# Maxima turned behind the weighing and sent from ScalarE's queue, with a new prologue

## What was changed

The maxima of the next unit are turned right behind the weighing, ahead of shifted scores 2, in every step but the first. VectorE copies the rows in place of ScalarE, and ScalarE's queue issues their transfer between its third and fourth exponent in place of SyncE's queue (the rows of units 0 and 1 excepted, which keep the old copy and queue). In the prologue the two halves of x come through two queues, the first unit's queries are turned, split and sent apart from the others, two fills of the keys' rows move from GpSimd to VectorE, the gates are read later, and there are 13 filler matmuls for 24 ahead of the first scores, 3 for 4 behind each, and 2 at three places of the first step. The query transfers wait for the high and the low part separately, and the first chunk of the feed-forward part is loaded in two halves.

```diff
--- before.py
+++ after.py
@@ -62,7 +62,7 @@
 XSLOTS = 5
 EPS = 1e-5
 PSLOTS = 10
-WARMUP, BUSY = 24, 4
+WARMUP, BUSY, SPARE = 13, 3, 2
 RSCALE = 1.0 / float(D) ** 0.5
 
 
@@ -321,12 +326,12 @@
 
                 b, k = divmod(u, UNITS)
                 c, j = divmod(k, 2)
-                sp.wait_ge(qt_lo_done, 2 * b + c + 1)
                 if u >= QSLOTS:
                     waited(sp, sp_passed)
                     sp.wait_ge(t_done, 2 * PAIRS * (u - QSLOTS + 1))
-                waited(sp, sp_passed)
-                for part in range(2):
+                for part, done in enumerate((qt_hi_done, qt_lo_done)):
+                    waited(sp, sp_passed)
+                    sp.wait_ge(done, 2 * b + c + 1)
                     rows = qt_parts[c][:, part, j, :].bitcast(F32)
                     for r in range(2):
                         at = r * 2 * D + part
@@ -355,20 +360,22 @@
             def pass_first_high(k):
 
                 c, j = divmod(k, 2)
-                sp.wait_ge(qt_hi_done, c + 1)
+                if k:
+                    sp.wait_ge(qt_hi_done, c + 1)
+                else:
+                    sp.wait_ge(first_hi, 1)
                 for r in range(2):
                     at = r * 2 * D
                     sp.dma_start(q_st[k][at:at + 2 * D - 1:2, :, :].bitcast(F32),
                                  qt_parts[c][:, 0, j, :].bitcast(F32)).then_inc(q_in[k], 16)
 
-            for t in range(ST):
-                sp.dma_start(x_ring[0][:, t, :], x_view[0, :, t, :]).then_inc(x_first[t], 16)
-            sp.dma_start(gates[:, 0:1], g_xattn.partition_broadcast(P)).then_inc(gates_in, 16)
-            sp.dma_start(gates[:, 1:2], g_ffn.partition_broadcast(P)).then_inc(gates_in, 16)
+            sp.dma_start(x_ring[0][:, 0, :], x_view[0, :, 0, :]).then_inc(x_first[0], 16)
+            load_x(1)
             sp.wait_ge(filled, 1)
             for n in range(QSLOTS):
                 sp.dma_start(q_st[n][ZROW:SROWS, :, :].bitcast(F32), o_sb[0:UH * S // P, 0:P]).then_inc(q_zeroed[n], 16)
-            load_x(1)
+            sp.dma_start(gates[:, 0:1], g_xattn.partition_broadcast(P)).then_inc(gates_in, 16)
+            sp.dma_start(gates[:, 1:2], g_ffn.partition_broadcast(P)).then_inc(gates_in, 16)
             for k in range(UNITS):
                 pass_first_high(k)
             load_v(0)
@@ -385,7 +392,7 @@
                 norming = not last and b is not NORMS
                 if u + 4 < ALL:
                     pass_q(u + 4)
-                if turned_early(u) < ALL:
+                if u == 0:
                     place_maxima(turned_early(u))
                 if k == 0 and b >= 2:
                     store_x1(b - 2)
@@ -397,12 +404,14 @@
                 if k == 3 and norming:
                     sp.wait_ge(keys_done, 2 * (b + 2))
                     load_k(b + 2)
-                if b is NORMS and k == 2:
-
-                    for v in (ALL - 4, ALL - 3):
-                        sp.wait_ge(q_in[v % QSLOTS], 64 * (v // QSLOTS + 1))
+                if b is NORMS and k >= 2:
+
+                    if k == 2:
+                        for v in (ALL - 4, ALL - 3):
+                            sp.wait_ge(q_in[v % QSLOTS], 64 * (v // QSLOTS + 1))
                         waited(sp, sp_passed)
-                    sp.dma_start(c_ln[:, :, :], x1c_view[0]).then_inc(c_in, 16)
+                    half = slice(2 * (k - 2), 2 * (k - 2) + 2)
+                    sp.dma_start(c_ln[:, half, :], x1c_view[0, :, half, :]).then_inc(c_first[k - 2], 16)
                 for kind, n in weight_moves(b, k):
                     if kind == "load":
                         load_weights(n)
@@ -572,9 +581,6 @@
                 pool.tensor_tensor(rstd[:, t:t + 1], var_eps[:, t:t + 1], minus_half[:, t:t + 1], ALU.pow).then_inc(first_rstd, 1)
             keys_for(0, 0)
             keys_for(0, 1)
-            for h in range(2):
-                fill_ones(2 + h, keys[1][h])
-            pool.wait_ge(filled, 6)
             norm_batch(1, True)
             split_maxima(0)
             pool.wait_ge(tanh_done, 1)
@@ -613,10 +619,12 @@
                     step(b, k, False, False)
 
             def norm_chunk(c, reused):
-                pool.wait_ge(c_in, 16 * (c + 1))
                 if reused:
+                    pool.wait_ge(c_in, 16 * c)
                     pool.wait_ge(c_turned, 2 * c)
                 else:
+                    for h in range(2):
+                        pool.wait_ge(c_first[h], 16)
                     pool.wait_ge(qt_turned, 2 * B)
                     for v in (ALL - 2, ALL - 1):
                         pool.wait_ge(q_in[v % QSLOTS], 64 * (v // QSLOTS + 1))
@@ -710,16 +718,24 @@
                 dve.tensor_reduce(low_table[:, at:at + 1], w_sb[:, piece(n)].bitcast(U16)[:, ::2], AX.X,
                                   ALU.max).then_inc(low_maxed, 1)
 
-            def first_low(c, src):
-
-                dve.wait_ge(qt_hi_done, c + 1)
-                dve.tensor_tensor(qt_parts[c][:, 1, :, :], src[:, :].rearrange("p (j s) -> p j s", j=2),
-                                  qt_parts[c][:, 0, :, :].bitcast(F32), ALU.subtract).then_inc(qt_lo_done, 1)
+            def first_low(c, halves, src, needed, done):
+
+                dve.wait_ge(*needed)
+                dve.tensor_tensor(qt_parts[c][:, 1, halves, :], src.rearrange("p (j s) -> p j s", s=S),
+                                  qt_parts[c][:, 0, halves, :].bitcast(F32), ALU.subtract).then_inc(done, 1)
+
+            def copy_maxima(u):
+
+                dve.wait_ge(m_turned, u + 1)
+                dve.wait_ge(m_in[u % 2], 16 * (u // 2))
+                dve.tensor_copy(m_rows[u % 2][:, :], tr_ps[0:2 * UH * ST, 0:P]).then_inc(m_copied, 1)
 
             for h in range(2):
 
                 dve.memset(v_aug[h][:, :, :, D + 1:VW], 0.0).then_inc(v_padded, 1)
                 dve.memset(v_aug[h][:, :, :, D:D + 1], 1.0).then_inc(v_padded, 1)
+            for h in range(2):
+                dve.memset(keys[1][h][ZROW:DROWS, :, :].bitcast(F32), 1.0).then_inc(ones_set, 1)
             for t in range(ST):
                 dve.wait_ge(x_first[t], 16)
                 tile_moments(x_ring[0], t, t, t)
@@ -729,10 +745,11 @@
                 waited(dve, dve_passed)
                 dve.tensor_scalar(by_depth(x_norm[:, t, :]), by_head(x_ring[0][:, t, :]), moments[:, t, 0:1],
                                   rstd[:, t:t + 1], ALU.subtract, ALU.mult).then_inc(x_normed, 1)
-            first_low(0, tr_ps)
-            first_low(1, o_ps)
-            for t in range(ST):
-                batch_moments(1, t, t == 0)
+            batch_moments(1, 0, True)
+            first_low(0, slice(0, 1), tr_ps[:, 0:S], (first_hi, 1), first_lo)
+            first_low(0, slice(1, 2), o_ps[:, 0:S], (qt_hi_done, 1), qt_lo_done)
+            first_low(1, slice(0, 2), t_ps[1][:, :], (qt_hi_done, 2), qt_lo_done)
+            batch_moments(1, 1, False)
             for u in range(HEAD):
                 for t in range(PAIRS):
                     maxima(u, t)
@@ -752,11 +769,10 @@
                     dve.wait_ge(low_maxed, WPIECES - SUMMED)
                     waited(dve, dve_passed)
                     dve.tensor_reduce(low_col[:, :], low_table[:, :], AX.X, ALU.max).then_inc(flag_step, 1)
+                if started and turned_early(u) < ALL:
+                    copy_maxima(turned_early(u))
                 for v, t in scored[0:2]:
                     maxima(v, t)
-                if first and k == 0:
-                    for t in range(ST):
-                        batch_moments(2, t, t == 0)
                 if started:
                     invert(u - 1)
                     if k == 1 and b >= 2:
@@ -765,6 +781,9 @@
                     divide(u - 1, (k - 1) % UNITS, 1)
                 for v, t in scored[2:]:
                     maxima(v, t)
+                if first and k == 0:
+                    for t in range(ST):
+                        batch_moments(2, t, t == 0)
 
             for k in range(UNITS):
                 step(0, k, True, False)
@@ -772,8 +791,11 @@
                 for k in range(UNITS):
                     step(b, k, False, False)
 
-            def chunk_moments(c, t):
-                dve.wait_ge(c_in, 16 * (c + 1))
+            def chunk_moments(c, t, first):
+                if first:
+                    dve.wait_ge(c_first[t // 2], 16)
+                else:
+                    dve.wait_ge(c_in, 16 * c)
                 if t == 0:
                     dve.wait_ge(x_normed, ST * B)
                 tile_moments(c_ln, t, ST * B + CT * c + t, t)
@@ -812,7 +834,7 @@
                 for i in range(IT):
                     hidden(c, i)
                     if not last and 3 <= i < 3 + CT:
-                        chunk_moments(c + 1, i - 3)
+                        chunk_moments(c + 1, i - 3, False)
                 if not last:
                     rows_low(c + 1, 0, 1)
                     rows_low(c + 1, 1, 0)
@@ -826,7 +848,7 @@
```

(88 more changed lines are left out.)

## The program it belongs to

```python
# x (8, 256, 512), ctx (8, 256, 128); 32 query heads, 8 key-value heads, depth 16
q = layernorm(x)
scores = einsum('bkgsd,bktd->bkgst', q_heads, ctx_heads) / sqrt(16)
att = einsum('bkgst,bktd->bkgsd', softmax(scores), ctx_heads)
x = x + tanh(g_xattn) * att
xn = layernorm(x)
g = (xn @ gate_w.T) * gate_s           # 512 -> 1408
u = (xn @ up_w.T) * up_s
x = x + tanh(g_ffn) * ((silu(g) * u) @ down_w.T) * down_s
```

## Where the time went without the edit

| what | value |
|---|---|
| time, three runs | 533.56, 537.33, 536.46 us |
| profiled execution: its own time, span | 534.96 us, 533.2 us |
| TensorE busy (matmuls) | 505.5 us, 95% of the span |
| VectorE busy | 287.8 us |
| ScalarE busy | 255.5 us |
| GpSimd busy | 248.5 us |
| mean granted TensorE clock | 0.973 of full speed |

### Profiler output for the unedited kernel

The page is one execution under the profiler, slowest core; times in us unless marked ns, Lnnn a source line. Parts: engine busy times, 40 slices in busy tenths (PEclk is TensorE's granted clock), DMA queues, the critical chain, the costliest instruction groups (busy, mean ns, idle before and its releaser), DMA issues.

```text
span 533.2 us, 7983 instructions
## 1 busy us (share of the span) xinstructions
PE 505.5 (95%) x2737; PEld 366.1 (69%) x2737; DVE 287.8 (54%) x419; ACT 255.5 (48%) x482; POOL 248.5 (47%) x311
## 2 busy tenths in 40 slices
PE   4999999999999999979799999999999999999994
PEld 4956666555656566545457888888888888888883
DVE  4658778776877777685814423524234333432224
ACT  1057788787888779666742222222232122222210
POOL 6674666757666757341404234441525225341222
PEclk9979999998999899898999999999999999999998
DMA  5956878978997848691105000150001400022002
GB/s 163 205 145 180 217 196 237 240 196 199 245 234 213 230 122 213 175 210 44 43 1 197 1 0 0 42 190 7 0 0 59 177 0 0 0 79 80 1 1 81
DMA packets 39139, 61.60 MB, mean 116 GB/s; under 512 B 4592, under 2 KB 24128, under 8 KB 38592
## 3 DMA queue, kind: packets, MB, share of 16 engines
q1 hardware_dynamic: 37824, 59.58, 41.1%
q10 hardware_dynamic: 1280, 1.57, 1.4%
HBM read 35.40 MB, written 17.04 MB: 98 GB/s over the span
## 4 chain that ended last, share of the span: by engine, by line
PE 86%; DMA 6%; DVE 2%; POOL 2%; issue 1%; ACT 1%; DVEq 0%; SPq 0%; POOLq 0%; ACTq 0%
PE gu_ps L1208 30%; PE acc_ps L1219 15%; PE t_ps L1036 12%; PE o_ps L1050 12%; PE s_ps L1018 9%; DMA q_st<-m_rows 6%; PE t_ps L1086 2%; PE tr_ps L1058 2%; PE gu_ps L1067 1%; PE tr_ps L1002 1%; DVE negmax L687 1%; DMA x_ring<-x 1%; PE tr_ps L1024 1%; POOL c_norm L493 1%; DVE y_sb L805 0%
## 5 line engine op out<-in xcount | busy, mean ns | idle before, releaser
L687 DVE TENSOR_REDUCE negmax<-s_ps 128x4 f32<-128x1024 f32 x128 | 150.9, 1217 | 60.9 <-PE s_ps L1018 60.5
L876 ACT ACTIVATE probs<-t_ps 128x512 f32<-128x512 f32 x256 | 146.1, 593 | 28.8 <-PE t_ps L1036 21.5
L1208 PE MATMUL gu_ps<-xt_hi,w_sb 128*128 128x512 f32 x352 | 139.1, 395 | 0.4 <-DVE hid L798 0.4
L1208 PE MATMUL gu_ps<-xt_lo,w_sb 128*128 128x512 f32 x352 | 139.0, 395 | 0.0
L628 POOL TENSOR_TENSOR hid_lo<-hid,hid_hi 128x512 fp32r<-128x512 f32 x44 | 57.0, 1295 | 144.1 <-ACT hid_hi L970 144.1
L1036 PE MATMUL t_ps<-q_st,keys 67*128 67x512 f32 x256 | 112.3, 455 | 10.5 <-DMA q_st<-m_rows 7.5
L793 DVE SCALAR_TENSOR_TENSOR silu<-th,gu_ps 128x512 f32<-128x512 f32 x44 | 30.2, 687 | 136.3 <-ACT th L962 136.3
L1036 PEld LDWEIGHTS t_ps<-q_st,keys 67*128 67x128 f32 x256 | 47.4, 193 | 56.4 <-ACT probs L876 29.0
L1018 PE MATMUL s_ps<-keys,q_st 65*128 65x256 f32 x512 | 85.8, 290 | 0.0
L1018 PEld LDWEIGHTS s_ps<-keys,q_st 65*128 65x128 f32 x512 | 77.3, 192 | 7.6
L962 ACT ACTIVATE th<-gu_ps,half_gs 128x512 f32<-128x512 f32 x44 | 30.3, 689 | 108.0 <-PE gu_ps L1208 108.0
(11 more groups left out here) (69 smaller groups left out, 443.5 us busy)
## 6 DMA issues: line engine op xcount, KB each, us to landing
q_st<-qt_parts SPq DMA_DIRECT2D x120, 128.0 KB, 4.5
w_scratch<-weights SPq DMA_DIRECT2D x16, 528.0 KB, 5.0
w_sb<-w_scratch SPq DMA_DIRECT2D x16, 528.0 KB, 5.1
x_scratch<-x_ring SPq DMA_DIRECT2D x8, 512.0 KB, 3.4
c_ln<-x_scratch SPq DMA_DIRECT2D x4, 1024.0 KB, 7.1
c_res<-x_scratch SPq DMA_DIRECT2D x4, 1024.0 KB, 5.3
out<-y_sb SPq DMA_DIRECT2D x16, 256.0 KB, 2.1
x_ring<-x SPq DMA_DIRECT2D x7, 512.0 KB, 6.5
```

The source lines that it names most:

```text
L687: dve.tensor_reduce(negmax[u % 2][:, 4 * t:4 * t + 4], s_ps[t % 2][:, :, :], AX.X, ALU.max, negate=True).then_inc(max_done, 1)
L876: act.activation(probs[n % PSLOTS][:, :], t_ps[j % 2][:, :], ACT.Exp, scale=RSCALE).then_inc(exp_done, 1)
L1208: mm = pe.matmul(gu_ps[slot][:, half, :], as_kind(w[:, k, i * P:(i + 1) * P]), as_kind(part[:, k, :]), start=(k == 0 and part is xt_hi), s ...
```

## A guess before measuring

TensorE was taken to bound the attention part, queries and a slow clock the start. Sum: 536.5 - 5 (row waits) + 2 (slack, issue) - 3 - 1.5 - 2 (start) = 527 us; 519 to 535 us in 8 of 10 cases.

## Measured

New time over old: 1.032, so slower.

The changed kernel takes 551.39 us in the median (546.59 to 556.43), beside 535.01 us for the kernel before in four runs: 1.032 times as long, with a 95% interval of 1.025 to 1.039. The profiled execution is the shortest of these runs, 546.59 us with a span of 544.7 us, so its trace shows about 11.5 us of the loss (544.7 against 533.2 us).

What follows compares the result with a forecast made beforehand.

Steps and rivals of the forecast that it cites:

- Earlier issue, earlier landing: Attention units: rows turned right behind the weighing and copied by VectorE could be sent 0.9 us earlier; 5 of 7.5 us back.
- The long wait on SyncE's queue: Attention: TensorE's single wait of 3.5 us for rows of maxima should go with SyncE's busy queue.
- ScalarE's issue under its third exponent: Attention: ScalarE issues the rows' transfer, 0.68 us for a copy of 0.27 us, while it runs its third exponent.
- The way to a slower time that the prediction named: ScalarE can't overlap the issue: fourth exponent 0.41 us later in 30 units, 12.3 us, time 542 us; slower by over 1% 0.11.
- The early turn: Attention: maxima turned right behind the weighing, so rows could be sent near 112.1 us instead of 113.04 us.
- 5 - 2 = 3 us: Attention: 5 us of row waits won back, less 2 us for lost slack and ScalarE's issue together.
- The loss of slack: Attention: the turn has 1 us less slack for the split; 2 us put on this and ScalarE's issue together.
- The start: Prologue and first step: first scores about 3 us earlier, fewer fillers and earlier turn 1.5 us, clock held 2 us.
- The spare fillers: Start: they should hold the clock and return half of what the slow stretch lost, 2 us.

## Review

### Why the prediction was wrong

**The main cause.** The attention works through 32 units, numbered from 0, and each needs the rows of its maxima before its shifted scores. The change made the kernel 16 us slower (551.4 against 535.0 us) because taking the rows of maxima off SyncE's queue also took away what kept SyncE's large transfers behind them. With the rows alone put back on SyncE's queue, and everything else of the change kept, the kernel took 527.4 us instead of 551.4 us; with the rows left on ScalarE's queue and SyncE merely made to wait until they were sent, 531.2 us. Both lie a little under the kernel before, which took 535.5 us beside them (0.982 and 0.987 of its time).

**Earlier issue, earlier landing: this step failed.** The prediction took the 0.9 us by which the rows are issued earlier as 0.9 us by which they land earlier. The first half is right: in the shortest steps without a wait the issue comes 3.5 us before the rows are used, where it came 2.6 us before. The second half assumed that the transfer itself stays as long. Before, SyncE waited for the copied rows, sent them, and only then issued x, keys, values and weights. After, SyncE waits for nothing of the kind and issues those ahead of the rows, in unit 12 from 4.0 us ahead on. In ten of the eleven units between 3 and 28 that wait, the rows, 16 KB, then get their first packet 2.8 to 4.1 us after the issue, where rows with nothing ahead of them get it after 1.3 us. The waits for rows rose from 7.5 to 12.5 us in place of falling by 5 us; 3.0 us of the 12.5 us are the first unit's, and from unit 2 to unit 28 the rise is 2.0 us.

**The price of a wait was left out.** A wait costs more than its length here: behind a wait of 0.76 us the granted clock fell from 1.00 to 0.50, that is from 2.4 to 1.2 GHz, and one weighing took 3.19 instead of 1.92 us. Between 41 and 290 us the changed kernel ran 27.3 us at the lower level, the kernel before 17.1 us, and the one with the rows back on SyncE 3.4 us. From unit 2 to unit 28 the change lost 8.8 us; longer waits for rows are 2.0 us of it. The clock was low for 20.5 us there against 11.6 us before; in the kernel before the first unit's weighing took 3.57 us at the lower level and a later one 1.85 us, so about half of these 8.9 us is lost, by this estimate 4 to 5 us. Not every wait is followed by a fall: between units 3 and 28 four of eight in the kernel before (0.43 to 3.52 us), six of eleven after (0.76 to 1.35 us). More waits brought more falls.

The Trainium skill, "TensorE: Matmul & The Clock Gate", section "HAM oscillation — how this bites in real kernels", describes the same chain: a wait for a DMA throttles the array, and the work behind it starts cold. This case's trace agrees on that order, with 3.19 against 1.92 us for the same 16 matmuls, but for six of eleven waits only.

**The long wait on SyncE's queue: it went, but not for the reason given.** The prediction expected the 3.5 us wait of one late unit to go when its rows leave SyncE's queue, as that queue was busy. Unit 28 has no wait after. But with the rows put back on SyncE's queue it has none either, so this came out by luck. Nor did the queue hold the issue up before: the copy of the rows ended at 233.10 us and SyncE issued them at 233.12 us, but their first packet came 3.7 us later, behind a load of 1 MB, a weight load and the query transfers, issued 5.6 to 2.4 us ahead on the same queue. The change also splits that load, the first chunk of the feed-forward part, into two halves a step apart; whether this or another part of the change removed the wait isn't shown.

**ScalarE's issue under its third exponent: right.** The way to a slower time that the prediction named, an issue that holds the fourth exponent up, didn't happen: the issue (93.29 us, 0.62 us) runs beside the third exponent (93.21 us, 0.60 us), and TensorE's waits for exponents rose only from 1.8 to 2.4 us. One place later waits of this kind did come: with the kernel before sending the rows behind its fourth exponent, and ScalarE still copying them, TensorE waited 9.3 us for exponents in 30 places. So the time ended on the other side by another way than the one named.

**The early turn: a gain once the order is restored, its own share open.** With the rows back on SyncE's queue and the rest of the change kept, units 2 to 28 took 187.6 us against 195.4 us before, 7.8 us less, where 5 - 2 = 3 us were forecast for waits won and slack lost. The 7.8 us include the wait of unit 28 (3.4 us of the gain lie in that step), so they aren't all the early turn's. The loss of slack was mis-sized the other way: TensorE waited 7.7 us for the split maxima there, 5.8 us more than before, against 2 us for all such costs. On the other side stand the waits for rows, gone but for the first unit's, and the clock, which was low for 3.4 us between 41 and 290 us instead of 17.1 us.

**The start: 6.5 us forecast, none came.** The first scores began 1.6 us earlier (14.61 against 16.19 us), not 3 us, and the first unit's rows were issued 3.6 us earlier (21.50 against 25.11 us). These rows of the changed kernel show the loads of the next keys and x ahead of them:

```profile
15.71 2.50 SPq L320 DMA_DIRECT2D k_raw<-ctx_t  x4
...
18.25 0.58 SPq L313 DMA_DIRECT2D x_ring<-x  x1
...
21.50 0.76 SPq L344 DMA_DIRECT2D q_st<-m_rows  x1
...
27.57 0.70 PE L1068 MATMUL t_ps<-q_st,keys 67*128 67x512 f32 x2 [3.00 <-DMA q_st<-m_rows]
```

The rows were taken up at 27.57 us against 27.71 us before, with TensorE idle for 3.0 us. The spare fillers were to hold the clock; behind that idle time it fell all the same, to a mean of 0.62 between 27.5 and 41 us where it had been 0.75, and unit 2 began 1.2 us later than before. With the first rows sent ahead of those loads the first shifted scores began at 24.00 us, but the next unit's rows waited 2.93 us instead.

**A smaller loss at the end.** In unit 30's step VectorE's copy of the rows waits behind 4.7 us of reductions over the weights, so it ends 2.7 us after the start of the turn (271.40 against 268.67 us), where ScalarE's copy ended 0.6 us after it. The kernel with the rows back on SyncE has this too (252.97 against 250.06 us), so it isn't what made the change slow.

### What to carry to other kernels

Before moving a small, urgent transfer to another queue, look at what the old queue's wait for it held back: an engine that waits, sends the small transfer and then issues large ones sets their order on the DMA engines, and a second queue doesn't keep it. If it must move, make the issuer of the large transfers wait for something that follows the small one. And price a wait on TensorE by what the clock does behind it, not by its length.

### What the runs showed of the hardware

A small transfer on a queue of its own didn't overtake the large ones that another queue had issued just before. In unit 11 of the changed kernel the two weight transfers issued 0.8 and 0.2 us ahead had their packets start from 110.32 to 114.26 us, and the rows, issued at 109.78 us from ScalarE's queue, had theirs start from 113.83 to 114.40 us, at the end of the large ones.

The Trainium skill, "DMA: Bandwidth & Descriptors", section "Issuing engines are not separate DMA queues", says that transfers started by ScalarE, SyncE or GpSimd run on the same 16 DMA engines and interleave. The 4.06 us to the rows' first packet fit such sharing. The Trainium skill, "DMA: Bandwidth & Descriptors", section "Queues, rings and completion order", has each DMA engine take turns between the queues that it has work for, packet by packet. Rows that stood in a queue of their own from soon after their issue would by that rule have come through early. Here they came last, and the measurement decides; whether they were held in the DMA engines' queues or ahead of them, the trace doesn't show.

With an issue of 0.62 us on ScalarE's queue ahead of the fourth exponent, and the copy of the rows moved to VectorE, TensorE's waits for exponents rose by 0.6 us in all (2.4 against 1.8 us). With the issue behind the fourth exponent, and the copy left on ScalarE, they rose by 7.5 us (9.3 against 1.8 us). The two kernels differ in both, so the place of the issue is the likely reason, not the shown one.
